# Order of node products and segment sums in a graph network's gather stages

### What does this kernel compute?

```python
def _sage_layer(x, src, dst, Wl, bl, Wr, a):
    msg = x[src]
    agg = jax.ops.segment_sum(msg, dst, num_segments=n)
    deg = jax.ops.segment_sum(jnp.ones((src.shape[0],), x.dtype), dst, num_segments=n)
    agg = agg / jnp.maximum(deg, 1.0)[:, None]
    out = agg @ Wl + bl + x @ Wr
    return jnp.where(out >= 0, out, a * out)
...
x = x + gnn(_layernorm(x), edge_index, ...)
x = x + ffn(_layernorm(x), ...)
```

### What does the change do?

In each block TensorE does the whole product of the block's node tile first (four fp32 matmuls), then both segment sums, where it did two of the four matmuls ahead of each sum. The product is started with `z_product`, which the other places of the gather stage use already. Nothing else changes: the programs of the other engines, the buffers and the number of matmuls stay.

```diff
-            def z_half(i, c, l, half):
-                t, s, n = at(i, c, 2)
-                if half == 0:
-                    pe.wait_ge(z_sb[s], l * uses(s) + n)
-                for q in (2 * half, 2 * half + 1):
-                    mm = pe.matmul(psZ(l, s), part(t, q), wz[:, q, :], start=(q == 0), stop=(q == C - 1))
-                if half == 1:
-                    mm.then_inc(z_ps[s], 1)
-
...
                 for nodes, edges in sum_blocks():
-                    for half, e in enumerate(edges):
-                        for node in nodes:
-                            z_half(*node, l, half)
+                    for node in nodes:
+                        z_product(*node, l)
+                    for e in edges:
                         segment_sum(*e, l)
-                    if len(edges) == 1:
-                        for node in nodes:
-                            z_half(*node, l, 1)
```

### Where does the old version spend its time?

One profiled execution on the slowest core, in us unless ns is written; L12 is line 12 of the kernel. 1 busy time (PEld: TensorE's weight loads), 2 busy tenths in 40 slices (PEclk: granted clock), 3 DMA queues, 4 the chain that ended last, 5 costly groups with the idle time before them and its releaser, 6 DMA issues.

```text
span 2629.2 us, 39161 instructions
## 1 busy us (share of the span) xinstructions
PE 2576.3 (98%) x9511; PEld 1564.0 (59%) x9511; DVE 1877.3 (71%) x5270; ACT 1460.0 (56%) x3392; POOL 953.0 (36%) x1054
## 2 busy tenths in 40 slices
PE   7999999999999999999999999999989999999999
PEld 3444445555588865555488875555456666666665
DVE  5555555555699966555599975557578888888886
ACT  2232245555388855555288865555335555555554
POOL 2222245554344445555233325555321212222220
PEclk9999999999999999999999999999999999999999
DMA  4444368887355558888345549888533343333331
GB/s 132 132 134 131 129 209 267 272 268 248 103 164 166 164 194 275 264 272 265 128 157 164 164 159 322 286 271 266 191 96 93 90 148 92 90 96 86 93 85 57
DMA packets 204806, 454.55 MB, mean 173 GB/s; under 512 B 34607, under 2 KB 34919, under 8 KB 204644
## 3 DMA queue, kind: packets, MB, share of 16 engines
q0 software_dynamic: 64928, 207.55, 28.3%
q10 hardware_dynamic: 69264, 126.12, 13.1%
q1 hardware_dynamic: 70452, 118.88, 12.9%
HBM read 242.17 MB, written 210.78 MB: 172 GB/s over the span
## 4 chain that ended last, share of the span: by engine, by line
PE 94%; DVE 2%; DMA 1%; ACT 1%; issue 1%; SPq 0%; another core or an unknown queue 0%; POOL 0%; ACTq 0%; DVEq 0%; POOLq 0%
PE psY L635 11%; PE psH L873 10%; PE psM L753 9%; PE psY L753 9%; PE psH L753 8%; PE psY L649 6%; PE psY L657 6%; PE psY L666 5%; PE psT L615 5%; PE psS L765 4%; PE psS L766 4%; PE psY L852 3%; PE psY L840 3%; PE psY L843 3%; PE psM L832 1%; PE psS L615 1%
## 5 line engine op out<-in xcount | busy, mean ns | idle before, releaser
L546 POOL DMA_INDIRECT rows<-y_rows,lists x471 | 487.3, 1035 | 466.6 <-PE psS L766 333.2
L1260 DVE TENSOR_TENSOR lows<-rows,highs 128x512 fp32r<-128x512 f32 x471 | 326.1, 692 | 368.1 <-ACT highs L903 335.1
L903 ACT ACTIVATE outs<-psS 128x512 f32<-128x512 f32 x471 | 279.5, 593 | 277.9 <-PE psS L766 257.7
L903 ACT ACTIVATE highs<-rows 128x512 fp32r<-128x512 f32 x471 | 294.6, 625 | 142.1 <-ACT outs L903 98.0
L765 PE MATMUL psS<-highs,sel 128*128 128x512 f32 x471 | 348.2, 739 | 9.6 <-ACT outs L903 7.5
L553 POOL DMA_INDIRECT rows<-sum_rows,nodeI x158 | 210.3, 1331 | 314.1 <-DVE rows L1268 299.3
L527 POOL TENSOR_TENSOR st<-st,small 128x1 f32<-128x1 f32 x158 | 90.0, 569 | 629.8 <-DVE st L1160 629.8
L635 PE MATMUL psY<-wy,res 128*128 128x512 f32 x632 | 286.0, 595 | 0.7 <-ACT res L903 0.7
L873 PE MATMUL psH<-wz,hTs 128*128 128x512 f32 x632 | 284.1, 592 | 1.5 <-ACT hTs L903 1.5
L903 ACT ACTIVATE outs<-psY 128x512 f32<-128x512 f32 x237 | 141.6, 598 | 224.3 <-PE psY L635 213.7
L753 PE MATMUL psM<-wz,res 128*128 128x512 f32 x544 | 255.4, 592 | 0.0
(11 more groups left out here) (186 smaller groups left out, 4495.4 us busy)
## 6 DMA issues: line engine op xcount, KB each, us to landing
sum_rows<-outs ACTq DMA_DIRECT2D x471, 256.0 KB
y_rows<-outs SPq DMA_DIRECT2D x237, 256.0 KB, 2.0
rows<-in_x POOLq DMA_DIRECT2D x78, 256.0 KB, 3.0
outs<-in_x SPq DMA_DIRECT2D x78, 256.0 KB
out_rows<-res SPq DMA_DIRECT2D x78, 256.0 KB, 3.6
rows<-y_rows,lists POOLq DMA_INDIRECT x471
rows<-sum_rows,nodeI POOLq DMA_INDIRECT x237
z_rows<-res SPq DMA_DIRECT2D x7, 512.0 KB
```

Source lines behind the costliest of these rows:

```text
L546: pool.indirect_dma_start(out=rows[:, t % RING, :], out_offset=None, in_=y_d, in_offset=bass.IndirectOffsetOnAxis(ap=col(srcT, t), axis=0) ...
L903: act.activation(o, i_, ACT.Copy).then_inc(signal, 1)
L1260: dve.tensor_tensor(lows[:, t % RING, :], rows[:, t % RING, :], highs[:, g, :].bitcast(F32), ALU.subtract)\
```

### What were the times without the change?

| | |
|---|---|
| median of 3 runs | 2630.55 us |
| profiled execution | 2630.86 us, span 2629.2 us |
| PE busy | 2576.3 us (98%), 9511 matmuls |
| DVE / ACT / POOL busy | 71% / 56% / 36% |
| chain that ended last | PE 94%, DVE 2%, DMA 1%, ACT 1% |
| gather stages | about 340 to 663, 1010 to 1323, 1600 to 1890 us |
| PE busy in 1100 to 1200 us | 99.11 us, granted clock 1.00, DMA share 0.83 |

### What happened to the run time?

Run time went up by 1.1%.

The changed kernel takes 2659.07 us (median of four executions; 2656.91 to 2661.69) against 2631.2 us before (four executions, 2630.32 to 2633.24): ratio 1.0109, 95% interval 1.0097 to 1.0122. It is 28 us slower. The profiled execution took 2661.69 us, the slowest of the four, beside 2630.86 us of before.

A forecast was written before the change was run, and what follows sets the result against it. TensorE was taken to set the pace in the gather stages. To the 2631.2 us before, 23 us for the 33 blocks without node tile and 1 us for the layer ends were added: 2655 us, range 2645 to 2662.

The forecast's parts named there:

- What bounds the stage: Gather stages: TensorE sets the pace without idle time; a block with a node tile stays at 4.37 us.
- Where the loss lies: Blocks without node tile, 11 a layer and 33 in all: only there does the path grow, 23 us more.
- Why these blocks grow: Block without node tile: sums ahead follow at 0.47 us, so its second sum's copy, high and low part chain lies on the path.
- The size of the term: Each block without node tile takes 2.12 us in place of 1.42: 0.70 us x 33 = 23 us more.
- the hand-over: In the chain of copy, high part and low part to the waiting sum: 0.04 us, within 2.26 us.
- The end of a layer: Half a product (about 1.7 us) leaves the stretch from last sum to mending: up to 5 us without slack, 1 added.
- The way to the other side: Fewer matmul alternations give back about 0.1 us in each of 201 blocks, parts being ready: 2612 us; chance of faster 0.05.

### Why was the prediction right, and where a term was mis-sized?

**What bounds the stage.** The prediction said that TensorE sets the pace, and that regrouping two half products and two sums leaves a block with a node tile at 4.37 us. Right: it takes 4.34 to 4.36 us after, without gaps. ScalarE and VectorE have 3.4 us of product to get the next tiles ready.

**Where the loss lies.** It said that the path grows only in the 33 blocks (11 a layer) that have no node tile to cover them. This is the main cause, and the runs show it from both sides. With the old order put back in just the blocks ahead of those 33, the kernel took 2634.1 us; with the new order in just those, it took 2660.9 us, the whole loss (before 2631, changed 2659). In the trace such a block grew from 1.42 to 2.26 us, from the last sum ahead of it to its own last sum. The 33 together grew by 27.8 us, and the medians differ by 28; the smaller terms below nearly cancel.

**Why these blocks grow.** A segment sum needs the high part of its edge tile, which ScalarE rounds, and the low part, which VectorE makes from it. The prediction said that the second sum of such a block waits for its low part, whose high part ScalarE makes only after its copy of the first of the two sums ahead. Right: those two sums are now 0.46 us apart in place of 2.18, and that chain no longer has a product to hide behind. In all 33 blocks the second sum started 0.14 to 0.15 us after the end of its low part. With ScalarE's program alone altered, both high parts ahead of both copies, the block fell to 1.44 us and the changed kernel to 2633.1 us. ScalarE works through its queue in order, and so a part that is ready to be made stands behind a copy that isn't. By the Trainium skill, PSUM — Partial Sum Buffer, "Engine vs sequencer instructions", the queues of ScalarE, VectorE and GpSimd are strictly first in, first out; the trace agrees, the high part started 0.50 us after the start of the copy ahead of it, though nothing else held it back: with both high parts put first it was made before the two sums ahead began.

**The size of the term.** The forecast had 0.70 us a block, 23 us in all; measured are 0.84 and 27.8. The chain from the earlier sum's second matmul through copy, high part and low part to the waiting sum was forecast at 2.26 us and took 2.42 (1133.02 to 1135.44 in the changed kernel's trace). Mis-sized was the hand-over: the forecast had 0.04 us for it in all, but there are two, 0.03 from ScalarE to VectorE and 0.15 from VectorE to TensorE (1135.29 to 1135.44). The high part also started 0.50 us after the copy and not 0.47. Of this, 0.03 came back, as the sum's second matmul followed its first after 0.30 us and not 0.33.

**The end of a layer.** Half a product no longer lies between a layer's last sum and the mending of the sums. The forecast put this at 1 us out of up to 5, with no reason given for the 1. It was undersized: with the last half product put back behind the last sum, TensorE's time from the mending to the next dense stage was 1.05 us shorter in the second layer, and 1.5 in the first once the 1.70 us are taken off that two products lost there to a granted clock of 0.50. The profiled executions of three kernels with each order at the end agree on about 2.7 us in all. The medians don't resolve it: the kernel with the half product put back took 2657.7 us, 1.4 less than the changed one. Behind the third layer's last sum no wait is new.

**The way to the other side.** It was said that fewer alternations between the kinds of matmul might give back 0.1 us a block, 20 us in all. By its own price of 0.05 us a sum, 0.1 us a block, halving them gives back only half of that, about 10 us. They gave almost nothing: without the three longest blocks of before (4.94, 4.79 and 5.00 us), the others average 4.362 us there against 4.356 after, 1.3 us in all. The rest of the 2.9 us by which all these blocks together got shorter is those three, and why they were long the runs don't show.

Taken together, the forecast of 2655 us was 4 us short of 2659.07. The mis-sized blocks make 33 x 0.14 = 4.6 us and the end of a layer 1.7. Against them stand 2.9 us that came off the blocks with a node tile, which the forecast put at nothing. That the total came within 4 us is in part the luck that these offset each other.

### What carries over to other kernels?

When steps on a saturated engine are regrouped, its steady blocks may not change at all; look at the irregular ones (here 33 of 234), where nothing covers the helpers' chain, and price that chain row by row with its hand-overs. A helper engine that works in order should make what doesn't depend on the pacing engine before it takes what does: with the new order of TensorE, that change of ScalarE's order alone took the kernel from 2659 to 2633 us, though not below the 2631 of before. Where a wait has several conditions, compare the ends of all of them with the start of the waiter; the releaser that is named can be the one that came second. And before a single profiled stretch is compared between kernels, compare its granted clock: here a stretch at 0.50 cost 1.70 us and hid the 1.5 us that an order of work had saved.

### What did the runs show of the hardware?

The hand-over to TensorE differed by engine: 0.05 to 0.06 us from the end of a ScalarE copy to the matmul that waited for it (1134.05 to 1134.11, first sum of the block), 0.15 us from the end of VectorE's low part (1135.29 to 1135.44; 0.14 to 0.15 in all 33 blocks). By the weight loads of the same matmuls it is 0.05 and 0.12 us:

```profile
1134.10 0.19 PEld L756 LDWEIGHTS psS<-highs,sel 128*128 128x128 f32 x1 [0.66 <-ACT outs L891]
...
1135.41 0.19 PEld L756 LDWEIGHTS psS<-highs,sel 128*128 128x128 f32 x1 [1.01 <-ACT outs L891]
```

What makes the difference the runs don't show.

In the profiled execution of the changed kernel TensorE's clock fell for a few microseconds ahead of the first segment sum, before anything that the change touches. Stretches of it (us; per engine busy us and records; then granted clock, DMA share, GB/s):

```profile
346.00:350.00 4.00, 2.12 (x5) 1.05 (x5) 3.67 (x10) 1.26 (x2) 3.09 (x4) 0.86 0.69 200
350.00:352.00 2.00, 2.00 (x3) 0.77 (x3) 0.07 (x1) 0.00 (x0) 1.19 (x2) 0.50 0.67 217
352.00:354.00 2.00, 2.00 (x7) 1.08 (x6) 0.63 (x2) 0.17 (x1) 0.00 (x0) 0.93 0.49 143
```

The granted clock of 0.50 is the lower level, 1.2 GHz. Just before, TensorE had been idle for 1.88 us, waiting for VectorE. The same wait (1.89 us) stands in the kernel before, where the clock stayed at 1.00. The product there took 5.40 us in place of 3.70, which is nearly all of the 1.8 us ahead of the first sum in the table, and part of why the profiled execution lies 2.6 us above the median. Of the five other profiled executions one (the kernel with the last block in the old order) had the dip at the same place, 0.59 from 350 to 352 us; the others kept 1.00 there. At the end of the first layer two kernels (the whole product only ahead of blocks without node tile, and the last block in the old order) fell to 0.50 behind a wait of 1.99 us, while the changed kernel kept 1.00 behind one of 2.08. What decides it the runs don't show.
